# Mamba input projections with sigmoids read from PSUM and rates and steps in column and row tiles; attention's mixing in column tiles

**Profiler page.** One profiled execution on the slowest core, in us unless ns is written; L12 is line 12 of the kernel. 1 busy time (PEld: TensorE's weight loads), 2 busy tenths in 40 slices (PEclk: granted clock), 3 DMA queues, 4 the chain that ended last, 5 costly groups with the idle time before them and its releaser, 6 DMA issues. The chain is left out here.

```text
span 3772.8 us, 69038 instructions
## 1 busy us (share of the span) xinstructions
PE 3279.5 (87%) x19186; PEld 2009.0 (53%) x19186; DVE 2747.4 (73%) x3912; ACT 1904.3 (50%) x3820; POOL 2170.1 (58%) x1311
## 2 busy tenths in 40 slices
PE   8969976888888888888889676999797975999999
PEld 4545543444554554445445564666576764555555
DVE  2459977999999999999999675444453337565665
ACT  2237765666666666666666553444343333334443
POOL 2237777999999999999999342222110113222222
PEclk9979987999999999999999876999898995999999
DMA  2224435666666566666664431001101112333332
GB/s 85 73 100 179 180 154 186 189 189 189 185 193 191 188 186 188 189 189 186 189 189 150 117 85 33 25 25 25 30 23 26 35 39 58 82 78 72 72 70 59
DMA packets 274492, 443.41 MB, mean 118 GB/s; under 512 B 123256, under 2 KB 206568, under 8 KB 266216
## 3 DMA queue, kind: packets, MB, share of 16 engines
q1 hardware_dynamic: 274408, 442.37, 39.1%
HBM read 358.44 MB, written 79.74 MB: 116 GB/s over the span
## 5 line engine op out<-in xcount | busy, mean ns | idle before, releaser
L1137 POOL TENSOR_TENSOR scan.part<-scan.state,scan.bc 128x992 f32<-128x992 f32 x512 | 1156.7, 2299 | 55.9 <-PE scan.y_ps L893 32.0
L893 PE MATMUL scan.y_ps<-scan.part,keep.ident 128*128 128x496 f32 x2048 | 989.1, 622 | 68.8 <-POOL scan.part L1137 68.1
L989 ACT ACTIVATE scan.decay_ps<-scan.ins,scan.a_neg 128x494 f32<-128x494 f32 x768 | 513.2, 673 | 451.7 <-DVE scan.state L1086 451.6
L893 PEld LDWEIGHTS scan.y_ps<-scan.part,keep.ident 128*128 128x128 f32 x2048 | 387.0, 203 | 559.9 <-issue 343.3
L1086 DVE TENSOR_TENSOR_SCAN scan.state<-scan.decay_ps,scan.drive 128x496 f32<-128x496 f32 x576 | 646.5, 1168 | 8.9 <-ACT scan.decay_ps L989 8.9
L2584 POOL TENSOR_TENSOR moe2.accT<-moe2.accT,moe2.wy 128x256 f32<-128x256 f32 x217 | 157.6, 726 | 441.6 <-DVE moe2.wy L2551 441.6
L2508 ACT ACTIVATE moe2.hid<-moe2.hid_ps,moe2.b 128x256 f32<-128x256 f32 x496 | 208.3, 471 | 341.5 <-PE moe2.hid_ps L2457 341.5
L2540 DVE TENSOR_SCALAR moe2.hid<-moe2.hid_ps,moe2.b 128x256 f32<-128x256 f32 x496 | 217.2, 479 | 189.8 <-PE moe2.hid_ps L2457 189.8
L1064 DVE TENSOR_TENSOR scan.drive<-scan.dtu_ps,scan.bc 128x992 f32<-128x992 f32 x288 | 336.2, 1168 | 9.6 <-ACT scan.dtu_ps L974 7.7
L938 PEld LDWEIGHTS scan.shared_ps<-scan.diag,scan.dtuT 124*128 124x128 f32 x2048 | 250.5, 193 | 76.7 <-issue 75.1
L2457 PE MATMUL moe2.hid_ps<-moe2.now,moe2.w 64*128 64x256 f32 x1984 | 283.9, 405 | 5.4 <-ACT moe2.now L2521 5.4
(11 more groups left out here) (287 smaller groups left out, 5348.4 us busy)
## 6 DMA issues: line engine op xcount, KB each, us to landing
scan.bc<-rates SPq DMA_DIRECT2D x384, 496.0 KB, 4.3
scan.ins<-spill SPq DMA_DIRECT2D x32, 1488.0 KB, 8.1
spill<-min.kept SPq DMA_DIRECT2D x32, 992.0 KB
scan.bc<-rates SPq DMA_DIRECT2D x128, 248.0 KB, 3.7
moe2.gates<-spread SPq DMA_DIRECT2D x62, 512.0 KB, 6.2
spill<-min.steps SPq DMA_DIRECT2D x32, 496.0 KB
tok.xt<-xT SPq DMA_DIRECT2D x16, 512.0 KB, 4.3
min.x<-turned.normT SPq DMA_DIRECT2D x32, 124.0 KB, 2.4
```

What stands on the lines that cost most here:

```text
L893: last = pe.matmul(y_ps[:, k, 0:PAIR], ident[:, :], part[n % DEPTH][:, k, :], start=False, stop=(n == STATES - 1), skip_group_check=True)
L989: act.activation((kept_decay if n in PE_DRIVES else decay)[k][:, :, 1:L], dt[:, :, 1:L], ACT.Exp, scale=a_neg[:, k, n:n + 1]).then_inc(dec ...
L1137: pool.tensor_tensor(part[n % DEPTH][:, :, :], state[n % DEPTH][:, :, :], over_tiles(bc[n % RING][:, 1, :], KH), ALU.mult).then_inc(parted, 1)
```

**Timings so far.**

| what | value |
|---|---|
| time, median of 3 runs | 3767.37 us (3766.32 to 3775.62) |
| the profiled execution's own time | 3774.64 us |
| its span | 3772.8 us |
| granted TensorE clock, mean of the execution | 0.912 |
| busy, of the span: TensorE, VectorE, ScalarE, GpSimd | 87%, 73%, 50%, 58% |
| projections, first to last convolution product | 235.3 to 531.9 us |
| projections, 300 to 400 us and 400 to 500 us: granted clock | 0.91 and 0.95 |
| attention's mixing, first to last product | 2862.0 to 3089.2 us |
| attention, 2900 to 3050 us: granted clock | 1.00 |

**Reference program.**

```python
def _mamba(x, in_proj_w, conv_w, conv_b, x_proj_w, dt_proj_w, dt_proj_b, ...):
    xz = jnp.einsum('bld,ed->ble', x, in_proj_w)            # 64 -> 2 * 256
    xs, z = jnp.split(xz, 2, axis=-1)
    xc = causal depthwise convolution of xs with 4 taps
    u = _silu(xc + conv_b)                                   # v * sigmoid(v)
    x_dbl = jnp.einsum('ble,fe->blf', u, x_proj_w)           # 256 -> 16 + 16 + 16
    dt_in, Bm, Cm = jnp.split(x_dbl, [DT_RANK, DT_RANK + D_STATE], axis=-1)
    dt = jax.nn.softplus(jnp.einsum('blr,er->ble', dt_in, dt_proj_w) + dt_proj_b)
    ...                                                      # the scan uses dt, Bm, Cm, u, _silu(z)

def _L1_attn_ref(m, ...):
    ...
    g = jax.nn.sigmoid(mn @ Wg + bg).reshape(N, L, H, C)     # 8 heads of 32
    att = jax.nn.softmax(att, axis=1)
    o = jnp.einsum('sth,tlhc->slhc', att, v) * g
    return o.reshape(N, L, H * C) @ Wo + bo
```

**Change tried.** In `mamba_in`, ScalarE reads the convolution from PSUM and makes a Sigmoid with the bias; VectorE makes (convolution + bias) times sigmoid from PSUM. The copy `conv` and the halved bias are gone, and the gate's Tanh becomes a Sigmoid. The rates of the two sequences go to rows 0 to 63 and 64 to 127 of one PSUM tile of 248 columns; the steps are four products of 32 rows each, in two rounds, and the bias of the steps is a weight row that meets a row of ones. The magnitude and the maximum are one instruction each in place of two. The Exp of two jobs are issued together, ahead of their two Ln. In `attend`, the values are the weights and the maps move, so that the mixing's output has the channels in its rows; four heads write four column tiles of 32. The copy and the turning are gone, and `project` and `finish` move up by one period.

```diff
 def project_xs(t, s):
     pe.wait_ge(x_in[s], t * 16 + 16)
-    wait_before(pe, conv_ready, t, s, KH)
+    wait_before(pe, u_ready, t, s, KH)
...
 def project_bcd(t, s):
...
-        last = pe.matmul(bcd_ps[0:BC + RANK, 0:PAIR], w_x[:, k, :], kept[s][:, U, k, :],
-                         start=(k == 0), stop=(k == KH - 1))
+        for b in range(2):
+            last = pe.matmul(bcd_ps[rows[b], 0:L], w_x[:, k, :], kept[s][:, U, k, b * L:(b + 1) * L],
+                             start=(k == 0), stop=(k == KH - 1), skip_group_check=True)
...
 def project_steps(t, s):
...
-    for k in halves:
-        pe.matmul(dt_ps[k][:, 0:PAIR], w_dt[BC:BC + RANK, k * P:(k + 1) * P],
-                  bcs[s][BC:BC + RANK, :], start=True, stop=True).then_inc(dt_done, 1)
+    for crossed in range(2):
+        if crossed:
+            pe.wait_ge(straight_done, (number(t, s) + 1) * 2)
+            pe.sem_inc(seen, 1)
+        for b in range(2):
+            k = (crossed + b) % 2
+            ranks = slice(b * D + BC, (b + 1) * D)
+            pe.matmul(dt_ps[:, k, b * L:(b + 1) * L], w_dt[ranks, k * P:(k + 1) * P],
+                      bcs[s][ranks, :], start=True, stop=True, skip_group_check=True
+                      ).then_inc(dt_done if crossed else straight_done, 1)
...
-def tanh_u(t, s):
+def sigmoid_u(t, s):
     wait_reuse(act, u_ready, t, s, per=KH)
+    act.wait_ge(xs_done, number(t, s) + 1)
     for k in halves:
-        act.wait_ge(conv_ready, number(t, s) * KH + k + 1)
-        act.activation(tu[s][k][:, :, :].rearrange("p b t -> p (b t)"),
-                       conv[s][k][:, :, :].rearrange("p b t -> p (b t)"), ACT.Tanh).then_inc(tu_ready, 1)
+        act.activation(su[s][k][:, :, :], xs_ps[:, :, part(k)], ACT.Sigmoid,
+                       bias=b_conv[:, k:k + 1]).then_inc(su_ready, 1)
...
-def exponential(t, s):
-    wait_reuse(act, lost_ready, t, s)
-    wait_reuse(act, log_ready, t, s)
-    act.wait_ge(mag_ready, number(t, s) * KH + KH)
-    act.activation(expo[s][:, :, :], mag[:, :, :], ACT.Exp, scale=-1.0).then_inc(expo_ready, 1)
 def logarithms(t, s):
     if s == 0:
         return
+    for pair in slots:
+        wait_reuse(act, lost_ready, t, pair)
+        wait_reuse(act, log_ready, t, pair)
+        act.wait_ge(mag_ready, number(t, pair) + 1)
+        act.activation(expo[pair][:, :, :], mag[pair][:, :, :], ACT.Exp, scale=-1.0).then_inc(expo_ready, 1)
     for pair in slots:
...
-pipeline(act, PAIRS, SLOTS, [(1, keep_bcd), (0, tanh_u), (0, tanh_z), (1, magnitude), (1, exponential),
+pipeline(act, PAIRS, SLOTS, [(1, keep_bcd), (0, sigmoid_u), (0, sigmoid_z), (1, magnitude),
                              (1, logarithms)])
...
 def activate(t, s):
     dve.wait_ge(gate_spilled[s], t * 16)
+    dve.wait_ge(su_ready, (number(t, s) + 1) * KH)
     for k in halves:
-        dve.wait_ge(tu_ready, number(t, s) * KH + k + 1)
         dve.scalar_tensor_tensor(out=kept[s][:, U, k, :].rearrange("p (b t) -> p b t", b=2),
-                                 in0=tu[s][k][:, :, :], scalar=1.0, in1=conv[s][k][:, :, :], op0=ALU.add,
-                                 op1=ALU.mult).then_inc(u_ready, 1)
+                                 in0=xs_ps[:, :, part(k)], scalar=b_conv[:, k:k + 1],
+                                 in1=su[s][k][:, :, :], op0=ALU.add, op1=ALU.mult).then_inc(u_ready, 1)
...
-pipeline(dve, PAIRS, SLOTS, [(0, keep_conv), (0, activate), (0, gate), (1, positive), (1, round_trip)])
+pipeline(dve, PAIRS, SLOTS, [(0, activate), (0, gate), (1, positive), (1, round_trip)])
...
 def mix(t, s):
...
-        for h in range(4 * k, 4 * k + 4):
-            at = (h % 4) * C
-            last = pe.matmul(o_ps[k][:, :].rearrange("p (r c) -> p r c", r=LC)[:, :, at:at + C],
-                             maps[:, h, :], v[s][:, :, h * C:(h + 1) * C], start=True, stop=True)
+        for r in range(LC):
+            at = ((r % 2) * 2 + r // 2) * P
+            for h in range(HEADS // 2):
+                head = k * (HEADS // 2) + h
+                last = pe.matmul(o_ps[k][h * C:(h + 1) * C, at:at + P], v[s][:, r, head * C:(head + 1) * C],
+                                 maps[:, head, :], start=True, stop=True, skip_group_check=True)
         last.then_inc(o_done, 1)
...
-pipeline(pe, CHUNKS, SLOTS, [(2, mix), (1, value), (1, gate_of(0)), (2, turn), (3, project),
-                             (1, gate_of(1))])
+pipeline(pe, CHUNKS, SLOTS, [(2, mix), (1, value), (1, gate_of(0)), (2, project), (1, gate_of(1))])
...
-pipeline(dve, CHUNKS, SLOTS, [(2, keep_o), (3, finish), (2, apply_gate)])
+pipeline(dve, CHUNKS, SLOTS, [(2, apply_gate), (2, finish)])
```

More of the change, by code:

```diff
@@ L471, with mamba_in @@
 U, SZ, DT = range(3)
-def mamba_in(nc, io, spill, rates, normT):
+def mamba_in(nc, io, spill, rates, normT, ident):
     with Scope(nc, "min") as sc:
@@ L492, in mamba_in @@
         x = [sc.sb(f"x{s}", [P, PAD + L]) for s in slots]
-        conv, tu = ([[sc.sb(f"{n}{s}{k}", [P, 2, L]) for k in halves] for s in slots] for n in ("conv", "tu"))
-        tz = [sc.sb(f"tz{s}", [P, 2, KH, L]) for s in slots]
+        su = [[sc.sb(f"su{s}{k}", [P, 2, L]) for k in halves] for s in slots]
+        sz = [sc.sb(f"sz{s}", [P, 2, KH, L]) for s in slots]
         kept = [sc.sb(f"kept{s}", [P, 2, KH, PAIR]) for s in slots]
         steps = [sc.sb(f"steps{s}", [P, KH, PAIR]) for s in slots]
-        bcs = [sc.sb(f"bcs{s}", [BC + RANK, PAIR]) for s in slots]
-        mag, back, lost, pos = (sc.sb(n, [P, KH, PAIR]) for n in ("mag", "back", "lost", "pos"))
-        expo, logs, most = ([sc.sb(f"{n}{s}", [P, KH, PAIR]) for s in slots] for n in ("expo", "logs", "most"))
+        bcs = [sc.sb(f"bcs{s}", [P, L]) for s in slots]
+        back, lost, pos = (sc.sb(n, [P, KH, PAIR]) for n in ("back", "lost", "pos"))
+        mag, expo, logs, most = ([sc.sb(f"{n}{s}", [P, KH, PAIR]) for s in slots] for n in ("mag", "expo", "logs", "most"))
         xs_ps = sc.ctx.enter_context(nc.psum_tensor("min.xs_ps", [P, 2, 512], F32))
         z_ps = sc.ctx.enter_context(nc.psum_tensor("min.z_ps", [P, 2, 512], F32))
-        dt_ps = [sc.bank(f"dt_ps{k}") for k in halves]
+        dt_ps = sc.ctx.enter_context(nc.psum_tensor("min.dt_ps", [P, KH, 512], F32))
         bcd_ps = sc.bank("bcd_ps")
@@ L507, in mamba_in @@
         x_in = [sc.sem(f"x_in{s}") for s in slots]
-        seen, xs_done, z_done, tz_ready, conv_ready, tu_ready, u_ready, sz_ready = (
-            sc.sem(n) for n in ("seen", "xs_done", "z_done", "tz_ready", "conv_ready", "tu_ready", "u_ready", "sz_ready"))
+        straight_done = sc.sem("straight_done")
+        seen, xs_done, z_done, sig_ready, su_ready, u_ready, sz_ready, cleared = (
+            sc.sem(n) for n in ("seen", "xs_done", "z_done", "sig_ready", "su_ready", "u_ready", "sz_ready", "cleared"))
         bcd_done, bcs_kept = sc.sem("bcd_done"), sc.sem("bcs_kept")
@@ L548, in store_rates @@
                     sp.wait_ge(bcs_kept, n + 1)
-                    for r in range(2):
-                        sp.dma_start(rates[bass.ds(n, 1), :, r:r + 1, :].rearrange("a n x c -> (a n) (x c)"),
-                                     bcs[s][r * STATES:(r + 1) * STATES, :]).then_inc(rates_sent[s], 16)
+                    sp.sem_inc(seen, 1)
+                    for b in range(2):
+                        for r in range(2):
+                            of = b * D + r * STATES
+                            sp.dma_start(rates[bass.ds(n, 1), :, r:r + 1, b * L:(b + 1) * L]
+                                         .rearrange("a n x c -> (a n) (x c)"),
+                                         bcs[s][of:of + STATES, :]).then_inc(rates_sent[s], 16)
+                sp.wait_ge(cleared, 3)
                 for b in range(2):
@@ L560, in _ @@
                                  ).then_inc(weights_in, 16)
[L561 to L564, removed]
+                for b in range(2):
+                    of = b * D + BC
+                    sp.dma_start(w_dt[of:of + RANK, :], io["dt_w"]).then_inc(weights_in, 16)
+                    sp.dma_start(w_dt[of + RANK:of + RANK + 1, :], io["dt_b"].rearrange("(a d) -> a d", a=1)
+                                 ).then_inc(weights_in, 16)
+                sp.dma_start(b_conv[:, :], io["conv_b"].rearrange("(k p) -> p k", p=P),
+                             allow_slow_non_contiguous=True).then_inc(weights_in, 16)
                 pipeline(sp, PAIRS, SLOTS, [(0, load), (2, store_gate), (3, store_rates), (4, store_steps)])
@@ L572, in _ @@
             def _(pe):
[L573 removed]
+                pe.wait_ge(weights_in, 16 * 10)
                 pe.wait_ge(taps_ready, CONV)
@@ L610, in project_steps @@
                     pe.wait_ge(bcs_kept, number(t, s) + 1)
-                    wait_before(pe, mag_ready, t, s, KH)
-                    wait_before(pe, pos_ready, t, s, KH)
-                    for k in halves:
-                        pe.matmul(dt_ps[k][:, 0:PAIR], w_dt[BC:BC + RANK, k * P:(k + 1) * P],
```

(56 more changed lines are left out.)

34 lines of the change are left out of this document (16 added, 18 removed).

**Estimate beforehand.** In the projections VectorE was to wait for the batched Exp with TensorE behind it; in attention TensorE was full. 3767 + 59 (waits) + 10 (clock) - 18 (attention) = 3818 us, range 3770 to 3875.

**Effect.** Slower: a run takes 1.6% more time than it did.

| | median | range | runs | ratio to the kernel before |
|---|---|---|---|---|
| before | 3769.72 us | 3766.32 to 3775.62 | 4 | 1 |
| changed | 3829.43 us | 3828.16 to 3839.86 | 4 | 1.0163 (95% interval 1.0140 to 1.0186) |

The change makes the kernel 59.7 us slower. The profiled execution of the changed kernel took 3839.86 us, with a span of 3838.1 us and a mean granted clock of 0.894, against 0.912 before. So the two traces differ by 65.3 us. It is the slowest of the four runs, 10 us over their median, and the traces put a little more on the change than the medians do.

What follows compares the result with a forecast made beforehand.

Steps and rivals of the forecast that it cites:

- VectorE stops being the limit: Projections: VectorE, full at 195 of 200 us, drops to about 5 us of work a pair as the 2118 ns product gets cheap.
- the chain of waits: Projections: VectorE waits for Exp, TensorE behind it; periods of 9.5 and 13.2 us, mean 11.35, +59 us over 32 pairs.
- small products on TensorE: Projections: the change was said to halve TensorE's small products; no separate time was given.
- the term for the clock: Projections: TensorE busy only some 60%, so a lower granted clock, 6 to 8 tenths; 10 us added.
- the term for attention: Attention, TensorE full at 7.4 us a chunk: a gain of 0.6 us a chunk, 18 us over 31 chunks.
- The turning: Attention on TensorE: this step goes away, saving 1.1 us a chunk (21.9 us for 20 chunks).
- The mixing: Attention on TensorE: 32 products, four heads side by side, fourfold instructions; from 2.0 to an estimated 2.5 us a chunk.
- The other side: Projections: Exp's wait hides behind GpSimd and TensorE, a pair takes 8.5 us; with attention 3717 us. Faster was given 0.14.

**Why the prediction was right in its sum, and which terms were wrong.**

The prediction was 3818 us, 48 us slower than the kernel before at 3769.72, with a range of 3770 to 3875. Measured were 3829.43 us, 59.7 slower. Its direction and its main mechanism, a wait for the batched Exp in VectorE's queue, held. Two of its terms did not: attention's gain was too small by 34 us and the loss by the clock too small by 33 to 53 us. They lie on opposite sides and nearly cancelled, so that the sum came within 12 us was in part luck.

**The main cause of the outcome.** The projections lose 108 us: the kernel took 3829.43 us, and with attention's part of the change alone 3721.60. The loss has two causes that were taken away one at a time. First, waits in the order of the queues. Exp was batched for two jobs, VectorE's round trip needs Exp and stands ahead of the next activation in VectorE's queue, and TensorE may not overwrite the convolution's PSUM before that activation. In the trace VectorE waits 11.4 us for Exp in every second job, and TensorE 5.6 us for VectorE. With Exp issued for each job the kernel took 3769.82 us, 60 less, though it loads more tables. Second, TensorE's clock. Idle for 2.2 and 5.6 us by turns, TensorE was granted 0.76 of its clock in place of 0.93, and the convolution, which is on the path, took 5.1 and 6.5 us in place of 3.62. With products that nobody reads put into the idle time the clock was 1.00 and the kernel took 3766.68 us, 63 less. Both together gave 3729.65, 100 of the 108 us. Attention's part takes off 52 us.

**Right: VectorE stops being the limit, and it brings nothing.** The prediction said that the activation's product would fall from 2118 ns to the gate's 658, and that VectorE would have about 5 us of work a pair. It measured 728 ns, and VectorE was 33% busy in place of 93%. (The 195 of 200 us that the prediction read as a full VectorE were a sum of rows whose instructions overlap; the engine was busy for 186.13 us, and sat idle for 13.9 before the activation.) What VectorE gave up was not turned into time, since the order of the waits took the limit over.

Why the product took 2118 ns, the trace of the kernel before shows by itself. Its first four such products in the projections ran while GpSimd was idle, the 49 from 268.7 us on beside its work. The view of the line in the two windows (shortest, median and longest in ns), and GpSimd's first instruction of the stage:

```profile
L700 DVE SCALAR_TENSOR_TENSOR min.kept<-min.tu,min.conv x4: 668/672/676, 243.5 to 250.7; 128x496 f32<-128x496 f32 x4
L700 DVE SCALAR_TENSOR_TENSOR min.kept<-min.tu,min.conv x49: 804/2754/2802, 268.7 to 499.7; 128x496 f32<-128x496 f32 x49
```

```profile
254.68 2.29 POOL L727 TENSOR_TENSOR min.lost<-min.expo,min.back 128x992 f32<-128x992 f32 x1 [33.94 <-DVE min.back L717]
```

The same instruction with both operands in SBUF takes 672 ns without GpSimd and 2754 beside it, while a product of this size with one operand in PSUM takes 658 to 728 ns beside GpSimd. So two operands in SBUF aren't slow by themselves, and what the change took away is their meeting with GpSimd. The Trainium skill, GPSIMD Engine Reference, § 1 Specifications, says that GpSimd shares its SBUF interfaces with VectorE and contends with VectorE instructions that have two SBUF inputs. The trace agrees, by these figures, though no run took GpSimd's work away.

**Right: the chain of waits.** The stage works through 32 pairs of sequences, two pairs in a short and a long period. A short period of 9.5 us and a long one of 13.2 were predicted, 22.7 together, worked out at the clock of the kernel before, 0.93, at which a convolution took 4.2 us. At the full clock, with the products added, the periods were 9.37 and 12.75 us, 22.1 together, against 19.1 before: 3.0 us for each of 16 double periods, 48 us, in place of the 59 predicted. Over the whole stage it was 346.2 against 296.6 us, 49.6. With 4.2 us in place of 3.62 for each convolution, as the prediction counted, the measured periods would be 23.3 us together and the waits an estimated 67 us. So the 59 lie between the two ways to count. Of the small products on TensorE the prediction said that they are halved; for a pair they went from 3.8 us (1.86 and 1.93) to 2.4 (1.06 and twice 0.69), by about a third, which changed the sum little.

**Wrong: the term for the clock.** The prediction added 10 us for it, without a working. The products added took back 63 us, and between the two kernels' stages 57 us (403.1 to 346.2). These bring the clock to 1.00, above the 0.93 of the kernel before; counted from 0.93 it is the rest of the 26.0 us for two pairs over the 23.3 above, 2.7 us, an estimated 43 us in all. The prediction had read in the page that where TensorE's busy share falls to 6 or 7 tenths the clock is 6 to 8 tenths. That holds for eight of the nine such slices (the ninth has 9 tenths) and came out right: 0.76 was granted. The step that failed is that this wasn't carried into the longest term of the path, the convolution. Its 4.2 us at 0.93 are 5.6 us at 0.7, an estimate, and 1.4 us for each of 32 pairs is 44 us. Measured were 5.11 and 6.49 us, since both convolutions began at the low clock (granted 0.70 and 0.54 while they ran). The Trainium skill, TensorE: Matmul & The Clock Gate, § What's actually happening, has it that the throttled clock is the default and activity releases it. By that rule added products whose results nobody reads should speed up the others, and the trace agrees: 1.00 in place of 0.76.

**Wrong: the term for attention.** Predicted were 18 us less, 0.6 us for each of 31 chunks; measured were 52 with that part alone. The turning, put at 1.1 us a chunk, was about right (0.93). The mixing was put at 2.5 us, because its instructions grow fourfold. It took 1.95, no longer than before: 64 records of 128 columns in 1.95 us are 30 ns each, where 16 records of 128 columns had taken 2.02 us, 126 ns each. So four column tiles did run side by side. And a wait was left out of the sum. Before the change TensorE stood idle for 0.6 us a chunk until VectorE had gated the last tile: the mixing's row of the trace of the kernel before, on which the prediction rested, has 12.3 us of such idle time in 150 us. Without the copy and the turning the tile is gated while TensorE does the next values and gates, and the wait is gone (0.0 in the changed kernel's row). 0.93, 0.66 and 0.07 us are the 1.66 us a chunk that were gained.

**The other side.** The prediction gave 3717 us for the case that the wait for Exp hides behind other work. It didn't hide. With the order of VectorE's queue alone mended, the kernel took 3796.17 us, and the next wait was there, for an input whose load stood behind a store that waited for GpSimd. With that load ahead of the store it took 3755.01. So two queues held the stage, one behind the other, VectorE's and then SyncE's, and one edit shows only the first.

What stays open is how the two causes divide: TensorE's low clock is itself a consequence of the waits, and the more of them an edit took away the higher the clock was (0.76, 0.78, 0.82 with the order of the queues mended step by step). The added products kept the clock up and left the order of the waits as it was, so their 63 us are the clock's part at this idle time, no more. A kernel with both queues mended and the products added was not run. Nor were two parts of the change undone by themselves. One is VectorE's copy of the convolution, without which xs_ps is held longer. The other is Sigmoid in place of Tanh: in the kernel before, ScalarE loads a table ahead of Tanh and of Ln, 11 and 11 in 200 us, and none ahead of Exp, while the changed kernel also loads one ahead of Exp, 1.28 us on the path of each long period, some 20 us in 16 by estimate. The prediction had this load in its sum. The one experiment on the tables, Exp for each pair, loads more of them and still gained 60 us, so they aren't the main loss.

**What to carry to other kernels.**

When an operation is batched over two jobs, look in every in-order queue for its first consumer and for what stands behind that consumer: here a helper step of one job held the activation of the next, and the engine that had been full fell to a third of its time with no gain. Price idle time on TensorE twice, once as the wait and once as the slow clock of the product that follows it, and more so when this product is on the path. And when a stage is priced, take the idle time printed behind a row into the sum as well as its busy time.

**What the runs showed of the hardware.**

Added work made the kernel faster: 16 products of 248 columns for every two jobs, none of them read, took 63 us off. The clock was granted at 1.00 in place of 0.76, and the convolution took 3.62 us in place of 5.1 and 6.5.

VectorE's product of two tiles in SBUF, 128x496 in float32, took a median of 672 ns before GpSimd had begun and 2754 ns beside it, in one and the same trace.

Fourfold the instructions cost no time in the mixing: 64 records with weights of 32 columns, in four column tiles, took 1.95 us for a chunk, and 16 records of the undivided form 2.02 us, though one record is as long in both (a median of 273 and 275 ns).

In the changed kernel ScalarE loaded a table ahead of Exp and another ahead of Ln, 1283 ns each. The Trainium skill, ScalarE: Activation LUTs, § Table sets: the hidden batching unit, names a set that holds both Exp and Ln, so that one load would do. The trace shows otherwise for this kernel as it was compiled: 7 loads before each of the two in 200 us, and 8 before the Sigmoid. Ln's load lay off the path here, as ScalarE then waited 4.30 us for TensorE; Exp's lay on it.
